# Words of active experts read once, later steps in one loop, and the next step's split moved behind the shared unit

## What was changed

Each engine reads the word of step 0 first and the five later words behind the first shared unit, into registers of its own; each later step then moves them down by one. All five later steps stand in one loop. The split of the next step's tokens (`high_columns`, `low_columns`), which was one tile behind each tile of the shared unit, is now all four tiles behind its last tile, under a condition that leaves it out in the last step.

```diff
                 used = eng.alloc_register(f"{eng_name}_used")
-                def load_used(i):
-                    eng.reg_mov(used, eng.value_load(active[0:1, bass.ds(i, 1)], min_val=0, max_val=2 ** E - 1))
+                coming = [eng.alloc_register(f"{eng_name}_coming{k}") for k in range(1, XSTEPS)]
+
+                def load_used(dst, i):
+                    eng.reg_mov(dst, eng.value_load(active[0:1, i:i + 1], min_val=0, max_val=2 ** E - 1))
+
+                def next_used():
+                    eng.reg_mov(used, coming[0])
+                    for k in range(len(coming) - 1):
+                        eng.reg_mov(coming[k], coming[k + 1])
...
-                load_used(0)
+                load_used(used, 0)
                 shared_unit(0)
+                for k, reg in enumerate(coming):
+                    load_used(reg, k + 1)
...
                 def later_step(i):
-                    load_used(i)
+                    next_used()
                     shared_unit(i)
...
-                with eng.Fori(1, XSTEPS - 1) as i:
+                with eng.Fori(1, XSTEPS) as i:
                     later_step(i)
-                later_step(XSTEPS - 1)
-
-            def has_next(i):
-
-                return not isinstance(i, int) or i < XSTEPS - 1
+
+            def for_next_step(eng, i, work):
+
+                if isinstance(i, int):
+                    for s in range(XN):
+                        work(i + 1, s)
+                else:
+                    with eng.If(i < XSTEPS - 1):
+                        following = nc.s_assert_within(i + 1, 1, XSTEPS - 1, skip_runtime_bounds_check_because="the If above")
+                        for s in range(XN):
+                            work(following, s)
...
                         low_hidden(base + s, s)
-                        if has_next(i):
-                            low_columns(i + 1, s)
+                    for_next_step(pool, i, low_columns)
...
                         make_hidden(base + s, s)
-                        if has_next(i):
-                            high_columns(i + 1, s)
+                    for_next_step(dve, i, high_columns)
```

## What the kernel has to compute

```python
shared_out = _swiglu(xf @ shared_gate_up.T) @ shared_down.T
affinity = jax.nn.sigmoid(xf @ gate_w.T)
_, sel = jax.lax.top_k(affinity + expert_bias, 3)            # 16 experts
sel_aff = jnp.take_along_axis(affinity, sel, axis=1)
gating = sel_aff / (sel_aff.sum(axis=-1, keepdims=True) + 1e-09)
hidden = _swiglu(jnp.einsum('td,efd->tef', xf, expert_gate_up))
expert_out = jnp.einsum('tef,edf->ted', hidden, expert_down)
routed_out = jnp.einsum('tk,tkd->td', gating, jnp.take_along_axis(expert_out, sel[:, :, None], axis=1))
out = shared_out + routed_out
```

## Baseline

| | before |
|---|---|
| median of 3 runs | 1111.64 us (1111.61 to 1113.34) |
| the profiled execution | 1112.89 us |
| its span | 1111.0 us |
| TensorE matmul busy | 1033.5 us (93%) |
| VectorE busy | 708.3 us (64%) |
| ScalarE busy | 653.4 us (59%) |
| GpSimd busy | 590.8 us (53%) |
| mean granted TensorE clock | 0.957 |

### Profiler output for the unedited kernel

The page is one execution under the profiler, slowest core; times in us unless marked ns, Lnnn a source line. Parts: engine busy times, 40 slices in busy tenths (PEclk is TensorE's granted clock), DMA queues, the critical chain, the costliest instruction groups (busy, mean ns, idle before and its releaser), DMA issues. The chain is left out here.

```text
span 1111.0 us, 26032 instructions
## 1 busy us (share of the span) xinstructions
PE 1033.5 (93%) x7208; PEld 939.2 (85%) x7209; DVE 708.3 (64%) x1712; ACT 653.4 (59%) x2227; POOL 590.8 (53%) x624
## 2 busy tenths in 40 slices
PE   6999689999999999999997988789998998989987
PEld 5878579999999999999996987579897897979987
DVE  3555556666666666666664538667766767766666
ACT  2333447777777777777775435346565665656655
POOL 1444335555555555555545407266766667766656
PEclk9999989999999999999998976699999999999999
DMA  8776000000000000000003000123333332423332
GB/s 324 248 242 233 1 1 2 1 0 0 0 0 0 0 0 0 0 0 0 0 1 117 5 1 11 41 88 115 117 116 116 107 123 87 127 103 115 115 116 87
DMA packets 22121, 76.63 MB, mean 69 GB/s; under 512 B 2834, under 2 KB 4498, under 8 KB 21746
## 3 DMA queue, kind: packets, MB, share of 16 engines
q1 hardware_dynamic: 19984, 70.28, 19.1%
q10 hardware_dynamic: 2018, 5.13, 1.2%
HBM read 70.09 MB, written 5.31 MB: 68 GB/s over the span
## 5 line engine op out<-in xcount | busy, mean ns | idle before, releaser
L1160 POOL TENSOR_TENSOR hidden_lo<-hidden,hidden_hi 128x384 fp32r<-128x384 f32 x216 | 238.8, 1106 | 124.2 <-ACT hidden_hi L1272 122.4
L740 ACT ACTIVATE probs<-attn_ps,neg_max 128x144 f32<-128x144 f32 x576 | 209.6, 421 | 45.5 <-DVE neg_max L801 45.5
L1330 DVE TENSOR_TENSOR silu<-silu,gates 128x384 f32<-128x384 f32 x192 | 123.0, 641 | 91.5 <-ACT silu L1258 57.4
L1258 ACT ACTIVATE silu<-g_ps 128x384 f32<-128x384 f32 x216 | 105.4, 488 | 85.5 <-PE g_ps L1200 84.4
L1272 ACT ACTIVATE hidden_hi<-hidden 128x384 fp32r<-128x384 f32 x216 | 113.3, 524 | 70.4 <-DVE hidden L1301 63.3
L740 ACT ACTIVATION_READ_ACCUMULATOR probs<-attn_ps,neg_max 128x1 f32 x576 | 142.3, 247 | 0.0
L639 PE MATMUL attn_ps<-xn,y 128*128 (+1 forms) x1024 | 141.9, 287 | 0.0
L639 PEld LDWEIGHTS attn_ps<-xn,y 128*128 128x128 f32 x1024 | 135.4, 191 | 3.1
L584 POOL TENSOR_TENSOR probs<-probs,inv_sum 128x1152 f32<-128x1152 f32 x64 | 135.4, 2115 | 0.0
L1301 DVE TENSOR_TENSOR hidden<-silu,u_ps 128x384 f32<-128x384 f32 x216 | 119.5, 553 | 15.4 <-PE u_ps L1200 2.7
L582 POOL TENSOR_TENSOR rest<-probs,inv_sum 128x144 f32<-128x144 f32 x64 | 27.7, 433 | 182.5 <-DVE inv_sum L781 182.5
(11 more groups left out here) (172 smaller groups left out, 2499.6 us busy)
## 6 DMA issues: line engine op xcount, KB each, us to landing
gates<-gates_dram SPq DMA_DIRECT2D x96, 384.0 KB, 4.0
patches<-xp SPq DMA_DIRECT2D x32, 858.0 KB, 4.5
out<-resid ACTq DMA_DIRECT2D x6, 768.0 KB, 3.3
gu_raw<-egu_t SPq DMA_DIRECT2D x1, 2176.0 KB, 8.5
down_raw<-ed_t SPq DMA_DIRECT2D x1, 1088.0 KB, 10.7
gates_dram<-gate_t_sb SPq DMA_DIRECT2D x6, 96.0 KB, 2.2
wt_sb<-w_tok SPq DMA_DIRECT2D x1, 384.0 KB, 3.7
posb<-pos SPq DMA_DIRECT2D x1, 72.0 KB, 5.0
```

The lines of the kernel that those rows point to most:

```text
L740: a = act.activation(probs[:, par, m, t, :], ps[:, 3 * m + g, bass.ts(t % 3, L)], ACT.Exp, bias=neg_max[:, par, m, t:t + 1], accum_out=row ...
L1160: pool.tensor_tensor(hidden_lo[:, s, :], hidden[:, s % 2, :], hidden_hi[:, s, :].bitcast(F32), ALU.subtract).then_inc(hidden_split, 1)
L1258: act.activation(silu[:, s % 2, :], g_ps[:, s % 2, 0:XC], ACT.Silu).then_inc(silu_done, 1)
L1330: dve.tensor_tensor(silu[:, s % 2, :], silu[:, s % 2, :], gates[:, bass.ds(b + s * XC, XC)], ALU.mult).then_inc(gates_free if last else ga ...
```

## Expected

TensorE was taken as the bound in the last 400 us, VectorE at step turns. The terms -1.5 + 1.5 - 4.9 + 2.0 + 0 summed to about -3 us, so 1108.5 us, range 1101 to 1114.

## Measured

The kernel now needs 0.89% more time.

The changed kernel is slower. It takes 1120.87 us (median of 17 runs, 1115.18 to 1127.87) against 1112.62 us before (17 runs, 1107.44 to 1116.65). The ratio is 1.0089, 95% interval 1.007 to 1.0108.

A forecast was written before the change was run, and what follows sets the result against it.

The forecast's parts named there:

- the piece as even: Behind the shared unit: its last product about 1.4 us earlier, against 4 x 1.12 us on GpSimd; counted as 0.
- the old gap: 4.04 us gap of issue in the straight-line last step; half clock for 3.00 us there, priced at 1.5 us more.
- the gap of the last step: Straight-line last step: removing its 4.04 us gap of issue gains 4.9 us, 3.4 without a matmul plus 1.5 for clock.
- the jump back: Start of the last step, now looped: it pays about 2 of the 3.4 us by which two starts differ.
- The words: Loads removed at step turns gain 0.3 us each, 1.5 in all; five loads behind the first shared unit cost 1.5.
- The strongest way to the other side: Unabsorbed 4.5 us GpSimd block costs 1 us at five steps, last step's gap moves to another jump: 1115 us; slower 0.20.

## Looking back

### Why the prediction was wrong

The forecast was 1108.5 us, 3 us less than before; the kernel took 1120.87 us against 1112.62 us, 0.9% more. In what follows a unit is one expert over the four tiles of a step; a step has nine of them, the shared expert's first. Lengths of units and steps are from one profiled execution of each kernel.

**The main cause.** GpSimd makes the low parts of the next step's tokens (`f_lo`) in four operations without a break, 4.85 us behind the shared unit, and the low parts of the running tiles (`hidden_lo`), which each down product waits for, stand behind them. The time that TensorE's down matmuls waited for `hidden_lo` went from 1.8 to 12.7 us. With the split in one piece alone the kernel took 1119.56 us (ratio 1.0081); with that part alone taken back out of the changed kernel it took 1115.44 us (ratio 1.0039 instead of 1.0089), so a good half of the loss came back (of the 12.1 us by which the 54 units had grown, 8.9 us). With GpSimd alone in one piece and VectorE tile by tile it was worst, 1125.48 us.

**The rest of the loss.** With the split put back, words and loop still cost 0.39%, where the forecast for them was a gain of 2.9 us. Most of it lies in the last four units of each of the five looped steps: 25.5 us against 24.7 to 24.8 us before, 3.7 us in all. The forecast had no such term. The piece alone does not bring it; the words alone and the loop alone each do (25.7 us). What makes these units longer stays open.

**Step that failed: the piece as even.** The prediction set the shared unit's earlier end (1.4 us) against the block on GpSimd, named the third tile of the unit behind it as the one that waits, and called the sum zero. The place was right: VectorE waited 1.93 us at the third tile. The sum was not. The shared unit did get shorter: with the piece alone the turn into step 2 and the unit behind it fell from 19.08 to 17.30 us, 1.8 us. But the block started late, since GpSimd first idled 2.25 us for ScalarE's last high part, and the block took 4.85 us and not 4 x 1.12 us. TensorE then stood for 2.28 us, and the third unit of a looped step grew from 6.85 to between 9.4 and 10.6 us. Starting the block ahead of the shared unit's last low part took away little: 3.0 us in step 0 and 0.6 us in the five others, because that last low part then waited in its turn. The size of a block against the slack of the chain decides, not its sum over the step: GpSimd's busy time hardly moved (590.8 to 588.9 us).

**Left out: the clock.** The prediction priced a lower clock for the old gap only. In the changed kernel TensorE's granted clock fell to 0.52 in a window of 3.00 us behind the wait of step 2 and stayed at 1.00 behind the same wait of step 3; the unit took 10.45 and 9.44 us. One minus the clock, times the length of the steps, gives 3.4 us before and 10.2 us after, and 3.4 us with the split put back tile by tile. So part of the cost of the waiting, about 7 us at most, is paid at half clock. The Trainium skill says in "TensorE: Matmul & The Clock Gate", section "What's actually happening", that a clock gate lets pulses through according to how busy TensorE has recently been; the fall behind the wait of step 2 agrees, and step 3 shows that a wait of the same length need not bring it.

**Mis-sized: the gap of the last step.** Forecast: 4.9 us gained, with a part for the clock. Measured: the unit that held the gap went from 10.77 to 7.65 us, 3.1 us, the clock's part included. The 4.9 us had counted as lost every us without a matmul in 13.50 us, and the same stretch without the gap has 1.0 us of them too (matmuls busy 12.46 us of 13.50 in the changed kernel).

**Mis-sized: the jump back.** Forecast: 2.0 us. Measured: the last step's first two units grew from 6.23 to 8.61 and from 7.41 to 8.01 us, 3.0 us. With 0.8 us at a later unit, the looped last step took 63.63 us against 62.98 us; its net gain of 2.9 us did not exist. The Trainium skill says in "Runtime: NRT & Kernel Launch", section "Instruction fetch mechanics", that a taken branch to code that is no longer held makes the engine wait for a fetch. The 2.88 us of issue between two instructions of the loop's own line, at the turn into step 2 of the kernel before, fit this; no run here separates the fetch from the jump.

**The words.** Forecast: 1.5 us lost in step 0 and 1.5 us gained at the turns. With the words alone the kernel took 1115.45 us (ratio 1.0039), and its units grew by 2.5 us. Step 0 lost nothing (58.01 against 58.78 us), and not because the loads were cheap: the second unit, where they stand, went from 7.31 to 11.35 us, 4.0 us against the 1.5 us forecast, with TensorE standing 3.0 us at its own five loads; the gap at the fourth unit went, 11.56 to 7.86 us. That the two cancel is chance as far as the runs show. The turn into step 2 became 2.0 us shorter, more than forecast, and the unit behind it 2.1 us longer, with a fall of the clock in that step (0.97 on average, 1.00 before). A turn is not gained before the next unit shows it.

**The strongest way to the other side** was the right mechanism, a block on GpSimd that is not absorbed. It was sized at 1 us per step; against the kernel with the split put back, steps 0 to 4 lost 2.89, 1.82, 1.45, 1.33 and 1.71 us. Its second half, that the gap of the last step only moves, came about too: 3.1 us gained, 3.0 us paid at the jump.

**Still open:** what lengthens the late units of the looped steps, and why VectorE's split in one piece saves 4.6 us of units beside GpSimd's block. Words and loop cost 2.5 and 6.3 us of unit length alone, but 3.1 us together; in part this is because the late units grow only once.

### What to carry to other kernels

Work for later that is put into one piece costs nothing in busy time, and yet it can hold up the chain by its own length less the slack at that place (here 4.85 us of block, 2.28 us of wait); put it between the operations of the running work, one at a time, above all on the engine that stands last ahead of TensorE: the same piece on VectorE cost nothing beside GpSimd's. Before calling a block absorbed, follow the first operation behind it to who waits for it, and add what a fall of TensorE's clock makes of the wait. A shorter turn between two steps is worth only what is left of it two units later.

### What the hardware showed that was not expected

The granted clock answered differently to the same wait: behind 2.28 us of idle time it fell to 0.52 for about 3 us in one step and stayed at 1.00 in the next. The step in which it fell had had one fall already, behind a wait of 1.84 us; the other had 1.58 us there and no fall.

The gates' multiplication on VectorE, with two inputs in SBUF, took 0.56 us at the median and 1.36 us at 862.34 us, started 0.07 us after a GpSimd operation of 1.01 us. The Trainium skill says in "SBUF — State Buffer", section "Who interferes with whom", that such an operation and one of GpSimd that reads SBUF contend for a shared port, which only one of them holds at a time. The end, 0.4 us after that of GpSimd's, agrees with a wait for the port in the main; no run here tests it.

Five loads of one word, about 0.3 us each, made the second unit 4.0 us longer. On TensorE they started 0.7 to 0.9 us apart, so more than half of that time lies between the loads, where the work on registers is done. With them a gap of 3.7 us at the fourth unit went, whose own code was unchanged; no run shows why.
